# Two-layer transformer kernel: the next job's first query and key product moved to the head of slot 2

## The edit

In the long steps whose next job is in layer one, TensorE makes the first query and key product of that job in slot 2, ahead of the two gate products, and no longer in slot 3; its bias pass moves with it ahead of the two GELUs, the product with the cosine from slot 4 to slot 3 (ahead of the attention's low half), the high rounding from slot 5 to 4, the low rounding from slot 5 to 4. For a next job in layer two, the product stands behind the gates in slot 2, and its two roundings move from slots 3 and 4 to slot 2. The banks of most products are dealt anew, with a table of their own for the first jobs. On the DMA queue the load of the residual follows the first stack's transfers instead of preceding them.

```diff
--- before.py
+++ after.py
@@ -74,8 +74,10 @@
 SMALL = 2048
 
 
-LONG_BANKS = {"mB": 2, "V": 0, "d0": 1, "d1": 2, "o0": 0, "o1": 1, "G0": 2, "G1": 0, "oT": 1, "q0": 0, "U0": 2, "mA": 2, "out": 1,
-              "U1": 0, "G2": 2, "G3": 1, "U2": 0, "U3": 1, "TB": 2, "q1": 0, "TA": 2}
+LONG_BANKS = {"mB": 2, "V": 0, "d0": 1, "d1": 2, "o0": 0, "o1": 1, "q0": 2, "G0": 0, "G1": 1, "oT": 2, "U0": 0, "mA": 2, "out": 1,
+              "U1": 2, "G2": 0, "G3": 1, "U2": 2, "U3": 1, "TB": 0, "q1": 2, "TA": 0}
+OPEN_BANKS = {"mB": 2, "V": 0, "o0": 0, "o1": 1, "oT": 1, "q0": 0, "mA": 2, "out": 1, "TB": 2, "q1": 0, "TA": 2}
+OPENING = {"mB": 1, "V": 2, "o0": 0, "o1": 0, "oT": 0, "q0": 3, "mA": 2, "out": 0, "TB": 0, "q1": 3, "TA": 4}
 SHORT_BANKS = {"mB": 2, "q0": 2, "o0": 0, "o1": 1, "q1": 2, "mA": 1, "oT": 0, "V": 1, "TA": 2, "out": 0}
 MADE_AFTER = {"mA": 0, "mB": 1, "o0": 2, "o1": 2, "oT": 2, "out": 2, "q0": -1, "q1": -1, "TA": -2}
 
@@ -231,6 +233,8 @@
                 return 1
             if name == "V":
                 return (SHORT_BANKS if j > SHORT else LONG_BANKS)[name]
+            if j <= OPENING.get(name, -1):
+                return OPEN_BANKS[name]
             return (SHORT_BANKS if name in MADE_AFTER and short(j + MADE_AFTER[name]) else LONG_BANKS)[name]
 
         def bank(j, name):
@@ -517,14 +521,17 @@
                             ffn_out(i - 4, 1, 1)
                         if on(i - 2):
                             o_turn(i - 2)
-                    if sl == 2 and on(i - 3, 0):
-                        gate(i - 3, 0)
-                        gate(i - 3, 1)
+                    if sl == 2:
+                        if on(i + 1, 0):
+                            project_qk(i + 1, 0)
+                        if on(i - 3, 0):
+                            gate(i - 3, 0)
+                            gate(i - 3, 1)
+                        if on(i + 1, 1):
+                            project_qk(i + 1, 0)
                     if sl == 3:
                         if on(i - 2):
                             turn_attn(i - 2)
-                        if on(i + 1):
-                            project_qk(i + 1, 0)
                         if on(i - 3, 0):
                             up(i - 3, 0)
                     if sl == 4:
@@ -1017,6 +1024,8 @@
                             sumsN(i - 4)
                         if i == B - 1:
                             low_w1(0)
+                        if on(i + 1, 1):
+                            qk1_lower(i + 1, 0)
                     if sl == 3:
                         if on(i - 4, 0):
                             moments(i - 4, 2, n.msN, False)
@@ -1025,15 +1034,15 @@
                             moments(i + 2, 0, n.msA, True)
                         if on(i - 3, 0):
                             gate_up(i - 3, 0)
+                        if on(i + 1, 0):
+                            times_cos(i + 1, 0)
                         if on(i - 2):
                             attn_low(i - 2)
                     if sl == 4:
-                        if on(i + 1, 1):
-                            qk1_lower(i + 1, 0)
                         if on(i - 3, 0):
                             hid_lower(i - 3, 0)
                         if on(i + 1, 0):
-                            times_cos(i + 1, 0)
+                            qk_lower(i + 1, 0)
                         if on(i - 2):
                             add_res(i - 2)
                     if sl == 5:
@@ -1041,8 +1050,6 @@
                             sumsB(i - 2)
                         if on(i - 3, 0):
                             gate_up(i - 3, 1)
-                        if on(i + 1, 0):
-                            qk_lower(i + 1, 0)
                         if i == B - 1:
                             low_w1(1)
                     if sl == 6:
@@ -1413,14 +1420,15 @@
                         high_w1(0)
                     if i == SHARED and sl in (1, 2):
                         high_half(3, sl - 1)
-                    if sl == 2 and on(i - 3, 0):
-                        gelu(i - 3, 0)
-                        gelu(i - 3, 1)
-                    if sl == 3:
+                    if sl == 2:
                         if on(i + 1, 0):
                             qk_bias(i + 1, 0)
+                        if on(i - 3, 0):
+                            gelu(i - 3, 0)
+                            gelu(i - 3, 1)
                         if on(i + 1, 1):
                             qk1_higher(i + 1, 0)
+                    if sl == 3:
                         if on(i - 2):
                             attn_high(i - 2)
                     if sl == 4:
@@ -1428,12 +1436,12 @@
                             take_m(i, 0)
                         if on(i - 3, 0):
                             hid_higher(i - 3, 0)
+                        if on(i + 1, 0):
+                            qk_higher(i + 1, 0)
                     if sl == 5:
                         if on(i - 3, 0):
                             gelu(i - 3, 2)
                             gelu(i - 3, 3)
-                        if on(i + 1, 0):
-                            qk_higher(i + 1, 0)
                         if i == B - 1:
                             high_w1(1)
                     if sl == 7:
@@ -1753,9 +1761,9 @@
                 if i == B + 1:
                     sp.wait_ge(n.out_made, B)
                     load_w1(2)
-                load_res(i - 1)
                 if on(i + 1):
                     build_stack(i + 1, 0)
+                load_res(i - 1)
 
             def short_step(i):
                 if on(i):
```

## The computation

```python
# layer one, x: (32, 256, 256), time_emb: (32, 256)
nx = _ada_rmsnorm(x, time_emb, w_norm1, t1_w1, t1_b1, t1_w2, t1_b2)
q = (nx @ wq + bq).reshape(b, s, N_HEADS, HEAD_DIM)
k = (nx @ wk + bk).reshape(b, s, N_HEADS, HEAD_DIM)
v = (nx @ wv + bv).reshape(b, s, N_HEADS, HEAD_DIM)
q = q * c + _rotate_half(q) * si
k = k * c + _rotate_half(k) * si
scores = jnp.einsum('bshd,bthd->bhst', q, k) / jnp.sqrt(jnp.float32(HEAD_DIM))
probs = jax.nn.softmax(scores, axis=-1)
attn = jnp.einsum('bhst,bthd->bshd', probs, v).reshape(b, s, D_MODEL)
x = x + attn @ wo + bo
nx = _ada_rmsnorm(x, time_emb, w_norm2, t2_w1, t2_b1, t2_w2, t2_b2)
gate = jax.nn.gelu(nx @ w_gate, approximate=False)
ff = gate * (nx @ w_up) @ w_down
return x + ff
# layer two, the same hidden size, 16 heads
h = _sln(hidden, w, ln_g, ln_b, Wg, bg, Wb, bb)
...
h1 = out @ Wp.T + bp + hidden
return _sln(h1, w, ln_g, ln_b, Wg, bg, Wb, bb) + h1
```

## Baseline

| what | before |
| --- | --- |
| median of 3 runs | 1843.82 us (1842.76 to 1845.31) |
| the profiled execution | 1844.2 us |
| its span | 1842.4 us |
| TensorE busy (PE) | 1774.2 us, 96% |
| VectorE busy (DVE) | 1390.9 us, 75% |
| ScalarE busy (ACT) | 1330.1 us, 72% |
| GpSimd busy (POOL) | 442.2 us, 24% |
| mean granted TensorE clock | 0.986 |

### Its profile

The page is one execution under the profiler, slowest core; times in us unless marked ns, Lnnn a source line. Parts: engine busy times, 40 slices in busy tenths (PEclk is TensorE's granted clock), DMA queues, the critical chain, the costliest instruction groups (busy, mean ns, idle before and its releaser), DMA issues.

```text
span 1842.4 us, 45205 instructions
## 1 busy us (share of the span) xinstructions
PE 1774.2 (96%) x17232; PEld 1458.5 (79%) x17232; DVE 1390.9 (75%) x2529; ACT 1330.1 (72%) x2125; POOL 442.2 (24%) x387
## 2 busy tenths in 40 slices
PE   7789999999999999999999999999999999999996
PEld 6568888888888888888888888888777777777774
DVE  5787777777777777777777776666888888888886
ACT  3477777677767776777677767776878787878774
POOL 1223232322232323232323232100111111111112
PEclk8799999999999999999999999999999999999998
DMA  7644444444435444434444444435777777777773
GB/s 175 147 88 84 93 82 87 88 93 82 87 88 93 81 90 94 87 81 89 94 88 84 86 95 96 81 76 97 137 142 150 140 149 143 149 147 145 138 144 76
DMA packets 133591, 196.59 MB, mean 107 GB/s; under 512 B 21569, under 2 KB 57953, under 8 KB 132994
## 3 DMA queue, kind: packets, MB, share of 16 engines
q1 hardware_dynamic: 131858, 191.73, 52.6%
q10 hardware_dynamic: 1520, 1.97, 0.7%
HBM read 49.86 MB, written 25.23 MB: 41 GB/s over the span
## 4 chain that ended last, share of the span: by engine, by line
PE 46%; issue 31%; DMA 9%; SPq 5%; POOL 4%; DVE 3%; ACT 2%; ACTq 0%; POOLq 0%; DVEq 0%
PE d_banks L289 11%; PE d_banks L290 9%; PE d_banks L291 9%; DMA stack<-qk_hl 8%; PE o_bank L375 6%; PE s_pair L343 5%; SPq L1696 5%; PE d_banks L295 3%; PE t_pair L364 3%; DVE mx L740 1%; POOL rstdb L1557 1%; ACT qk_hl L1291 1%; POOL qk_sw L1590 1%; POOL gated L1590 1%; DMA x_in<-mid_n 0%
## 5 line engine op out<-in xcount | busy, mean ns | idle before, releaser
L740 DVE TENSOR_REDUCE mx<-s_pair 128x4 f32<-128x1024 f32 x508 | 621.4, 1223 | 242.7 <-PE s_pair L343 238.2
L1240 ACT ACTIVATE probs<-t_pair 128x1024 f32<-128x1024 f32 x508 | 521.2, 1026 | 279.6 <-PE t_pair L364 272.2
L289 PE MATMUL d_banks<-nbh,wh 128*128 128x256 f32 x1024 | 299.0, 292 | 0.7 <-DVE qk_hl L900 0.7
L343 PE MATMUL s_pair<-stack 48*128 48x256 f32 x2032 | 258.3, 333 | 35.1 <-DMA stack<-qk_hl 23.7
L290 PE MATMUL d_banks<-nbh,wl 128*128 128x256 f32 x1024 | 287.9, 281 | 0.0
L291 PE MATMUL d_banks<-nbl,wh 128*128 128x256 f32 x1024 | 286.9, 280 | 0.0
L375 PE MATMUL o_bank<-probs,val 128*17 128x256 f32 x4096 | 274.3, 386 | 2.7 <-ACT probs L1240 2.7
L343 PEld LDWEIGHTS s_pair<-stack 48*128 48x128 f32 x2032 | 153.2, 187 | 115.3 <-DMA stack<-qk_hl 32.3
L289 PEld LDWEIGHTS d_banks<-nbh,wh 128*128 128x128 f32 x1024 | 192.6, 188 | 32.8 <-issue 28.7
L364 PE MATMUL t_pair<-stack 49*128 49x256 f32 x2032 | 204.2, 279 | 0.8 <-ACT probs L1240 0.6
L290 PEld LDWEIGHTS d_banks<-nbh,wl 128*128 128x128 f32 x1024 | 192.7, 188 | 0.0
(11 more groups left out here) (142 smaller groups left out, 3761.2 us busy)
## 6 DMA issues: line engine op xcount, KB each, us to landing
stack<-qk_hl SPq DMA_DIRECT2D x753, 128.0 KB, 4.7
qk_sw<-qk SPq DMA_DIRECT2D x256, 64.0 KB, 2.0
x_in<-in_x SPq DMA_DIRECT2D x32, 256.0 KB, 3.2
x_res<-in_x SPq DMA_DIRECT2D x32, 256.0 KB, 2.5
mid<-x_rowed SPq DMA_DIRECT2D x32, 256.0 KB, 4.8
mid_n<-x_nrm SPq DMA_DIRECT2D x32, 256.0 KB, 3.3
x_in<-mid_n SPq DMA_DIRECT2D x32, 256.0 KB, 6.4
x_res<-mid SPq DMA_DIRECT2D x32, 256.0 KB, 5.6
```

The costliest lines, as they stand in the source:

```text
L289: mm(o, ah, bh, start=start and k == 0, stop=False, skip_group_check=True)
L343: last = mm(banks[par][:, q * S:(q + 1) * S], stack[p0:p0 + ROWS, r, sl, 0, q * P:(q + 1) * P], stack[p0:p0 + ROWS, r, sl, 1, :], start=Tr ...
L740: V.tensor_reduce(mx[:, half, :, s::HALF].rearrange("p q c -> p c q"), pair[:, :, :].rearrange("p c (q k) -> p c q k", q=TT), AX_X, ALU.ma ...
L1240: A(probs[:, g % 2, :, h:h + 2, :].rearrange("p k j q -> p j k q"), pair[:, :, :].rearrange("p c (k q) -> p c k q", k=TT), ACT.Exp, scale= ...
```

## A guess before measuring

TensorE was taken to bound the long steps; -18 us for the stack waits and +31 us for waits in slot 4 gave +13 us, for 1856 us. The prediction was 1855 us, between 1834 and 1867 us.

## On the chip

Slower: a run takes 1.1% more time than it did.

| what | before | after |
| --- | --- | --- |
| median | 1844.09 us (1842.76 to 1845.31, 4 runs) | 1863.67 us (1859.32 to 1869.26, 4 runs) |
| ratio to before | | 1.0108, 95% interval 1.008 to 1.0136 |
| span of the profiled execution | 1842.4 us | 1862.7 us |

The account below looks back on a forecast made before the run.

Parts of the forecast that it names:

- Removing the wait for the stack: Head of each long step, where TensorE's first score product waits for its job's stack: all 28 waits go, about -18 us.
- The wait for the low half: Slot 4, 28 steps with next job in layer one: low half about 1.3 us later, TensorE waits 1.1 us, +31 us.
- ScalarE's slot 2: Bias pass ahead of the table load may make it run late, but that wait would lie under the low half's.
- The steps whose next job is in layer two: Long steps outside the 28 whose next job is in layer one: the prediction gave them no term.
- The sum: Whole kernel: +13 us, for 1856 us.
- The stated rival: VectorE reaches the low half sooner or other TensorE waits go: slot 4 under 0.3 us, about 1832 us; faster 0.24.

## Afterwards

### Why the prediction was right in its direction and short in its size

**The main cause.** The kernel got slower because the attention's low half, made by VectorE in slot 3, came too late for TensorE in slot 4 in the 28 steps whose next job is in layer one. There the turning of the maxima needs the bank that the low half is made from, and the output product right behind it needs the low half itself. Slot 4 grew from 4.71 to 5.99 us. With nothing but the product with the cosine put behind the low half in VectorE's list, slot 4 took 5.39 us and the kernel 1846.5 in place of 1863.7 us; with the low half ahead of the product of gate and up ("gate times up") as well, 4.99 us, and the kernel 1835.5 us, below the 1844.1 of the kernel before.

**Removing the wait for the stack, forecast as -18 us: right, and a little small.** Slot 7, which ended in that wait, fell from 5.27 us in the mean to 4.54, 0.7 us in each of the 28 steps, about 20 us. The 0.65 us of the forecast was the wait's mean by the row of waits; the slot itself lost 0.7 us with it. The transfers of that stack were issued 18.7 us after the first score matmul of slot 1, which came at 592.02, and not 23.1 us after it (620.80 in the kernel before). On the DMA queue in the kernel before:

```profile
640.69 0.33 SPq L1662 DMA_DIRECT2D x_res<-in_x  x1
643.91 3.89 SPq L1696 DMA_DIRECT2D stack<-qk_hl  x6
```

and in the changed kernel:

```profile
610.74 3.90 SPq L1704 DMA_DIRECT2D stack<-qk_hl  x6
614.68 0.59 SPq L1670 DMA_DIRECT2D x_res<-in_x  x1
```

The load of the residual, which now follows them, was issued 3.2 us ahead of them before. No run has the load's place changed alone, so what the sooner product and what the new place gave is not shown apart.

**The wait for the low half, forecast as 1.1 us in slot 4: right in its mechanism, 0.18 us short in each step, 5 us in all.** VectorE walks its list in order, and nothing ahead of the scores of slot 3 was left to do: it was idle 3.58 us until they came, and then made the maxima, the moments, gate times up and the cosine product before the low half, without a gap. The product that left slot 3 took 1.4 us from TensorE's side of this race and the cosine product added 0.6 us to VectorE's, as the prediction said; the low half ended 1.24 us later in the race (2.70 us after the first score matmul of slot 4, and 1.46 before), against 1.3 forecast. What made the term larger were the 0.15 us from the end of the low half (608.11) to the first matmul that waited for it (608.26), and the slower start behind it: the output product began 0.12 us after the turning, and 0.03 us in the kernel before.

**ScalarE's slot 2, which with the bias pass ahead of its table load might run late, at no cost of its own: right in the cost, and the lateness did not come.** Its GELUs ended 0.70 us after the first score matmul of slot 3 (0.71 before) and its exponentials of that slot 3.04 us after it (3.05 before). It was slot 3 that got shorter, 2.66 us in place of 4.11, so that the transposed scores of slot 4 had to wait for these exponentials and began 0.18 us later. As long as the low half was late this cost nothing of its own. It comes out once the low half is early: slot 4 then took 4.99 and not 4.71 us, about 8 us over 28 steps, a term that the prediction did not have.

**The steps whose next job is in layer two, taken as unchanged: wrong, 4 us.** The forecast added the wait for 28 steps and was silent on the four others. In these the product stands behind the gates in slot 2, and its bank (2, in the new dealing) is the one that the turning of the attention takes in slot 3. It comes back only when the low rounding has read it, behind the high rounding. The product is the last thing that TensorE does in slot 2, so both roundings fall into slot 3. The changed kernel there, on TensorE, VectorE and ScalarE:

```profile
1161.16 0.39 PE L368 MATMUL t_pair<-stack 49*128 49x256 f32 x4
1162.88 0.63 PE L299 MATMUL d_banks<-ident,xn 128*128 128x128 f32 x4 [1.32 <-DVE qk_hl L907]
```

```profile
1161.86 0.88 DVE L907 SCALAR_TENSOR_TENSOR qk_hl<-d_banks,vec,qk_hl 128x256 fp32r<-128x256 f32 x2 [2.77 <-ACT qk_hl L1307]
```

```profile
1159.14 1.09 ACT L1326 ACTIVATE gated<-d_banks 128x512 f32<-128x512 f32 x2
1160.99 0.84 ACT L1307 ACTIVATE qk_hl<-d_banks,vec 128x256 fp32r<-128x256 f32 x2 [0.76 <-PE d_banks L295]
```

The GELUs were done at 1160.23 and did not hold the high rounding: ScalarE then waited 0.76 us for the product. High and low rounding took from 1160.99 to 1162.74, and the turning began at 1162.88. Slot 3 waits 1.4 us, slot 4 gets 0.36 us back that it used to wait, and each step is 1.0 us longer. With that product and its high rounding put ahead of the gates and the GELUs, slot 3 of these steps fell from 4.05 to 2.67 us, which confirms the place. The kernel with this change alone took 1865.0 us all the same, since its first such product waited 2.76 us for weights still being rounded and then ran slowly.

**The sum.** Forecast +13 us, by 31 less 18. Measured by the steps of the trace: 28 x 1.28 = 36, less 20, plus 4, is 20 us, and the medians differ by 19.6. So the sum was 7 us short: 5 in the wait for the low half and 4 in the four steps left out, less 2 by which the gain was larger. The stated rival, that slot 4 would cost under 0.3 us and the time would be about 1832 us, is what the kernel does once the low half stands first: 0.28 us and 1835.5 us. The changed kernel itself did not take that way. So it was the order of three VectorE instructions that decided on which side of the kernel before the change fell.

### What to carry to other kernels

When work is moved out of a slot of the busiest engine, that slot gets shorter for every other engine too: look at what those have to finish in it, with the idle time just ahead of each as its slack. Here it was VectorE's low half first, and with that mended ScalarE's exponentials, 0.28 us in each step, although neither engine had begun later against that slot's start. If the result that is waited for stands behind others in an in-order list, put it first before anything is judged; here this turned a loss of 1.1% into a gain of 0.5%. And go through each kind of step by itself, the few at the end as well: for every buffer dealt anew, ask which engine gives it back, and what that engine waits for.

### What the runs showed of the hardware that was not expected

**One VectorE product doubles when a GpSimd product has begun first.** The cosine product took 0.68 us in the changed kernel, where it began at 606.83 and GpSimd's sine product at 607.03; that one took 1.60 us. With only the low half put ahead of it, the cosine product began at 595.39 and GpSimd's at 595.00: now it took 1.44 us and GpSimd's 1.28. Either way the later of the two ended long after the first, GpSimd's by 1.12 us and VectorE's by 0.55 us, which is all but 0.16 and 0.13 us of what each takes when it is not held up (1.28 and 0.68 us). The Trainium skill has this on the page "SBUF — State Buffer", section "SBUF: two separate sides": the shared pair of ports is an exclusive lock held for a whole instruction, also between a VectorE operation with two SBUF inputs and a GpSimd operation that reads SBUF, and the one that comes second waits. The traces agree in both orders, but for those 0.16 and 0.13 us. It did not lengthen the slot behind it: slot 5 was 3.71 us either way.

**A switch of ScalarE's table took 1.28 us and no more.** In the changed kernel the GELUs ended at 603.45, the load began at 603.47, and the exponentials began at 604.76. The page "ScalarE: Activation LUTs" of the Trainium skill, section "What ACT_TABLE_LOAD costs", puts the load at about 1283 ns, as measured here, and adds a drain of about 1380 ns for each switch; this trace has no room for the drain, and the measurement decides.

**A gap of 2.8 us on TensorE cost 1.6 to 2.7 us more.** In the changed kernel with the first query and key product of layer two ahead of the gates, TensorE idled 2.76 us in step 31, the first such step. The windows that follow (us, busy of each engine, granted clock, DMA share, GB/s):

```profile
1150.00:1157.00 7.00, 7.00 (x71) 6.24 (x73) 5.27 (x10) 3.11 (x6) 4.30 (x3) 1.00 0.64 191
...
1160.00:1164.00 4.00, 3.74 (x17) 3.77 (x18) 0.16 (x1) 0.75 (x2) 0.00 (x0) 0.50 0.96 174
1164.00:1168.00 4.00, 4.00 (x29) 3.74 (x28) 0.99 (x3) 2.53 (x4) 0.00 (x0) 0.73 0.00 0
1168.00:1172.00 4.00, 3.98 (x44) 2.91 (x42) 3.22 (x7) 3.77 (x5) 0.70 (x1) 1.00 0.00 0
```

The granted clock, full before the gap, was at 0.50 behind it, which is the 1.2 GHz level: matmuls of 256 columns started every 0.21 us from 1160.61 to 1166.15, and every 0.12 us after that. Slot 2 of that step was 5.4 us longer. With the low half moved first as well, the same slot had the same gap of 2.76 us, the slow matmuls behind it ran for 3.6 us only, and it was 4.3 us longer; what sets this length no run shows. The waits of 0.83 and 1.32 us of the changed kernel left the clock at 1.00 in the windows around them.
